# Attention and gated MLP on eight cores: the second block of x in two transfers, and V of its first half ahead of K

## The edit

The transfer of block 1 of x (rows 512 to 1023) becomes two transfers of 256 rows, each with its own semaphore. In the list of units, the V unit of rows 512 to 767 (`('V', 0, 2)`) moves ahead of the K unit of the block (`('K', 0, 1)`), in both roles, and waits for the first of the two transfers; the seven matmuls without a use go ahead of that wait. K of the block waits for the second transfer. On a core of role 0 the Q unit still follows K of the block, and the V unit of rows 768 to 1023 is still last in the list.

```diff
     def _first_units(self):
         if self.role is ROLES[0]:
-            return [('K', 0, 0), ('V', 0, 0), ('V', 0, 1), ('K', 1, 0), ('K', 0, 1), ('Q', 0, 0), ('V', 0, 2),
+            return [('K', 0, 0), ('V', 0, 0), ('V', 0, 1), ('K', 1, 0), ('V', 0, 2), ('K', 0, 1), ('Q', 0, 0),
                     ('V', 0, 3)]
         out = []
         for i in range(7):
-            out += [('K', 0, i), ('V', 0, 2 * i), ('V', 0, 2 * i + 1)]
+            out += [('V', 0, 2), ('K', 0, 1), ('V', 0, 3)] if i == 1 else [('K', 0, i), ('V', 0, 2 * i), ('V', 0, 2 * i + 1)]
             if i == 0:
                 out += [('K', 1, 0), ('Q', 0, 0), ('Q', 0, 1)]
@@ semaphores
+    sem_xh = sem('sem_xh')
@@ tensor_program, project, K
                         if a == 0 and i:
-                            if i == 1:
-                                busy(7)
                             pe.wait_ge(sem_xin[i], 16)
@@ tensor_program, project, V
                         pe.wait_ge(sem_wv[a % 2], 16 * (a // 2 + 1))
+                    if first == 0 and a == 0 and i == 2:
+                        busy(7)
+                        pe.wait_ge(sem_xh, 16)
@@ gpsimd
-            pool.dma_start(x01[:, :, 512:1024], d['x'][1]).then_inc(sem_xin[1], 16)
+            pool.dma_start(x01[:, :, 512:768], d['x'][1][:, :, 0:256]).then_inc(sem_xh, 16)
+            pool.dma_start(x01[:, :, 768:1024], d['x'][1][:, :, 256:512]).then_inc(sem_xin[1], 16)
```

## The computation

```python
Q = jnp.einsum('bse,hed->bhsd', x, Wq) + bq[None, :, None, :]
K = jnp.einsum('bse,hed->bhsd', x, Wk) + bk[None, :, None, :]
V = jnp.einsum('bse,hed->bhsd', x, Wv) + bv[None, :, None, :]
scores = jnp.where(causal[None, None], jnp.einsum('bhsd,bhtd->bhst', Q, K) * scale, -jnp.inf)
o = jnp.einsum('bhst,bhtd->bhsd', jax.nn.softmax(scores, axis=-1), V)
o = jnp.transpose(o, (0, 2, 1, 3)).reshape(x.shape[0], s, H * D)
x = _layernorm(x + o @ Wo + bo)                      # first norm
gate, up = x @ wg.T, x @ wu.T                        # wg, wu, wd: int32 / 127
x = _layernorm(x + (silu(gate) * up) @ wd.T)         # second norm
```

## Where the time went without the edit

| what | value |
|---|---|
| median of 3 runs | 1155.68 us (1154.2 to 1155.7) |
| the profiled execution's own time | 1155.28 us |
| its span on the slowest core (core 1) | 1153.7 us |
| spans of all cores | 1151.1 to 1153.7 us |
| PE (matmul) busy | 1131.8 us, 98% |
| ScalarE busy | 620.7 us, 54% |
| VectorE busy | 366.5 us, 32% |
| chain that ended last | PE 94%, DMA 3%, DVE 1% |

### Its profile

The page is one execution under the profiler, slowest core; times in us unless marked ns, Lnnn a source line. Parts: engine busy times, 40 slices in busy tenths (PEclk is TensorE's granted clock), DMA queues, the critical chain, the costliest instruction groups (busy, mean ns, idle before and its releaser), DMA issues.

```text
span 1153.7 us, 29150 instructions; the slowest of 8 cores (1151.1 to 1153.7 us)
## 1 busy us (share of the span) xinstructions
PE 1131.8 (98%) x11882; PEld 675.7 (59%) x11882; DVE 366.5 (32%) x712; ACT 620.7 (54%) x723; POOL 96.7 (8%) x172
## 2 busy tenths in 40 slices
PE   7999999999999999999999999999999999999997
PEld 3667767767677667777666544444444455555443
DVE  1342232322323223232345664212223332121233
ACT  0039999999999999999999644111110021111100
POOL 4000000000000000001140101111100011110000
PEclk9999999999999999999999999999999999999999
DMA  9952100111000110042578668455420145553011
GB/s 133 159 102 43 25 13 7 34 22 25 12 7 13 25 18 20 7 83 81 118 188 178 130 121 157 73 78 82 79 56 37 55 90 89 82 87 56 19 55 58
DMA packets 51050, 78.33 MB, mean 68 GB/s; under 512 B 20896, under 2 KB 29216, under 8 KB 50016
## 3 DMA queue, kind: packets, MB, share of 16 engines
q0 software_dynamic: 30480, 64.37, 31.5%
q1 hardware_dynamic: 20288, 11.75, 3.8%
q10 hardware_dynamic: 144, 0.26, 0.1%
HBM read 112.80 MB, written 7.86 MB: 105 GB/s over the span
## 4 chain that ended last, share of the span: by engine, by line
PE 94%; DMA 3%; DVE 1%; issue 1%; POOL 1%; ACT 0%; POOLq 0%; DVEq 0%; ACTq 0%
PE ps_s L901 13%; PE ps_s L907 13%; PE bank_o L879 13%; PE ps_s L847 12%; PE ps_s L820 9%; PE ps_u L755 9%; PE ps_u L776 8%; PE ps_u L820 4%; PE ps_u L766 4%; PE ps_u L797 3%; DMA x<-x 3%; PE ps_s L797 1%; PE ps_s L776 1%; PE ps_s L755 1%; ACT PT L947 0%
## 5 line engine op out<-in xcount | busy, mean ns | idle before, releaser
L947 ACT ACTIVATE PT<-ps_s 128x1024 bf16<-128x1024 f32 x546 | 524.9, 1025 | 42.9 <-PE ps_s L847 34.8
L879 PEld LDWEIGHTS bank_o<-V,PT 128*128 128x128 bf16 x4368 | 167.5, 97 | 51.9 <-issue 22.0
L879 PE MATMUL bank_o<-V,PT 128*128 128x65 bf16 x4368 | 190.0, 193 | 0.2 <-DVE PT L1061 0.2
L966 ACT ACTIVATE gs<-ps_s 128x512 bf16<-128x512 f32 (+1 forms) x96 | 54.9, 572 | 225.0 <-PE ps_s L901 224.9
L901 PE MATMUL ps_s<-x1T,wgb 128*128 128x512 bf16 (+1 forms) x768 | 171.2, 366 | 0.0
L907 PE MATMUL ps_s<-x1T,wub 128*128 128x512 bf16 (+1 forms) x768 | 171.2, 366 | 0.0
L847 PE MATMUL ps_s<-Q2T,K2T 64*128 64x256 bf16 (+1 forms) x2964 | 168.8, 243 | 2.0 <-ACT PT L947 1.9
L1083 DVE TENSOR_TENSOR hT<-ps_s,gs 128x512 bf16<-128x512 f32 (+1 forms) x96 | 63.2, 658 | 232.6 <-PE ps_s L907 218.1
L847 PEld LDWEIGHTS ps_s<-Q2T,K2T 64*128 64x128 bf16 x2964 | 98.1, 94 | 43.9 <-issue 29.4
L907 PEld LDWEIGHTS ps_s<-x1T,wub 128*128 128x128 bf16 x768 | 75.1, 98 | 80.4
L755 PE MATMUL ps_u<-x,wk_sb 128*128 128x512 bf16 x464 | 117.4, 380 | 4.2 <-DMA x<-x 3.4
(11 more groups left out here) (66 smaller groups left out, 616.1 us busy)
## 6 DMA issues: line engine op xcount, KB each, us to landing
wgb<-wg POOLq DMA_DIRECT2D x48, 256.0 KB, 4.1
wub<-wu POOLq DMA_DIRECT2D x48, 256.0 KB, 4.9
xq_sb<-bo POOLq DMA_DIRECT2D x15, 512.0 KB, 7.5
xq_sb<-xq POOLq DMA_DIRECT2D x15, 512.0 KB, 12.6
x<-x POOLq DMA_DIRECT2D x7, 1024.0 KB, 38.4
y<-y SPq DMA_DIRECT2D x14, 512.0 KB, 2.7
wd_sb<-wd POOLq DMA_DIRECT2D x6, 1024.0 KB, 11.4
wk_sb<-wk POOLq DMA_DIRECT2D x8, 256.0 KB, 4.2
```

Source lines behind the costliest of these rows:

```text
L879: inst = pe.matmul(ps_o[:, qt, k, :], PT[:, m % NSLOT, k, c:c + 128], V2[:, (p // 2) % 2, kc, 2 * (p % 2) + k, :], start=(kc == 0 and qt = ...
L947: act.activation(PT[:, no % NSLOT], ps_s[no % 3][:], AF.Exp, scale=SCALE).then_inc(sem_exp, 1)
L966: act.activation(gs[:, no % 2, 0:n], ps_s[1 + no % 2][:, 0, 0:n], AF.Silu, scale=1.0 / 127.0).then_inc(sem_silu, 1)
```

## Forecast, written ahead of the run

It took TensorE (98% busy) to bound both roles and odd cores to set the time: 1155.68 + 0.5 us, less a little for fewer cores competing to be slowest, about 1155.9 us, range 1153.6 to 1158.6.

## Measured

Change in run time: +0.24%.

The changed kernel took 1158.19 us (median of 13 runs) where the kernel before took 1156.11 us (13 runs). The ratio is 1.0024, 95% interval 1.0014 to 1.0033: slower by about a quarter of a per cent. The profiled execution took 1159.06 us, and its slowest core (core 3) had a span of 1157.5 us. Three of the 13 runs before and one of the 13 after were 5 to 14% longer, a state in which the cores of a die show a lower granted clock; they count in the medians but in no ratio and in no mean of spans here.

The account below looks back on a forecast made before the run.

Parts of the forecast that it names:

- the 1.75 us of the V unit: Even cores, wait for block 1: V of the first half fills the gap from 26.6 to 28.4 us, saving 1.75 us.
- odd cores were to lose 0.5 us: Odd cores wait 1.59 us for block 3, so the queue's delay of 0.5 us arrives there.
- the odd cores were to set the time: Slowest odd core at 1153.7 us, slowest even one at 1153.3, so little of the even cores' gain is seen.
- the sum: Even cores 1.75 less 0.5, about -1.25 us; odd cores +0.5; the whole kernel about 1155.9 us.
- 0.5 us for the smaller pieces: Transfer of block 1: twice as many pieces of half the size add 0.5 us to its 8.25 us.
- the strongest way to the slower side: Half-size pieces cost nearly as much as whole ones: block 1 up to 8.25 us longer, time up to 1163.9; slower 0.18.
- The length of a block: Queue of x: blocks 1 and 3 land 16.5 us apart on an odd core, so a block takes about 8.25 us.
- The 0.16 us of the odd cores: Odd core's wait for block 1: only 0.16 us can be saved, and the wait for block 3 swallows it.
- its slack on even cores: Even core's wait of 3.51 us for block 1, taken as room for the 0.5 us of smaller pieces.
- every delay of the queue reaches the odd cores at block 3: Odd cores wait 1.59 us for block 3, so any delay of the queue arrives there, put at 0.5 us.

## Afterwards

### Why the prediction was wrong

**What it said.** It forecast next to no change: 1155.9 us for 1155.68. Even cores were to save the 1.75 us of the V unit less 0.5 us, odd cores were to lose 0.5 us, and the odd cores were to set the time. The kernel took 1158.19 us, and 1.0024 times as long as the kernel before. That lies inside the range that was named, 1153.6 to 1158.6 us, but the sum does not lead there.

**The main cause: block 1 lands 2.6 us later behind the transfer ahead of it when it is divided along the rows, and everything behind it in the queue lands later too.** From the landing of the first Q weights to that of the whole block the kernel before took 6.3 us and the changed one 8.9 us. With the two transfers by rows put alone into the kernel before, the order of the units left as it was, it was 8.8 us and the kernel took 1.0040 times as long. With two transfers by features, whose pieces are as long as before, it was 6.6 us and the ratio was 0.9998. With the new order and one transfer it was 6.1 us and the ratio 1.0006. So neither the number of transfers nor the order costs the time: the division along the rows does, which cuts each piece in half. The records of the single pieces agree: a piece of 1 KB took 111 ns and one of 512 bytes 72 ns, so twice as many take 30% more engine time (148 us for 114).

**The step that failed: 0.5 us for the smaller pieces.** The prediction saw that there would be twice as many pieces of half the size, and put 0.5 us on the block for them. It measured 2.6 us. The mechanism had been named, as the strongest way to the slower side, up to 8.25 us for the block, but the term in the sum was set without any row behind it: the trace of before has no transfer of this kind to compare with. The length of a block was read too long as well: 8.25 us was half the time from block 1 to block 3 on core 1, with a transfer of Q weights between them, and the means of eight cores in the same trace are 6.3 us for block 1 and 6.4 us from block 1 to block 2.

The Trainium skill ("DMA: Bandwidth & Descriptors", section "Specifications") puts the least size for full rate at 512 bytes. The pieces here, 1 KB read and 512 bytes written, are not under it, and the block still took two fifths longer (8.9 us for 6.3), so the measurement decides against reading that figure as a promise. The same page of the Trainium skill, section "Why small descriptors are slow (HBM only)", gives about 3 cycles of overhead for each packet beside one cycle for 32 bytes; an estimate from that page is 2 x 35 cycles instead of 67, or 4.5%, 0.3 us. The measured 2.6 us is far above it.

**The V unit: as forecast within the noise, and given back.** On core 0 V of the first half ran at 29.17 us, while the second half was still under way, and the even cores ended 1.3 us earlier with it than with the two transfers alone (1155.1 against 1156.4 us, uncertain by about 0.6 us). The forecast was 1.75 us, and it was read from one core: in the trace of before the even cores waited 3.51, 1.62, 0 and 1.41 us for block 1, and the one without a wait was the slowest even core, so with the landings of before V could not have saved anything there. The 0.16 us of the odd cores was one core's too; the others waited 1.0 to 1.5 us.

**Even cores: what follows a late landing was missing from the sum.** 2.6 less 1.75 is +0.9 us. The mean span of the even cores rose by 2.0 us, from 1153.1 to 1155.1. The traces show where, as means of the four even cores of one execution each. K of the block started 2.1 us later than before (31.8 against 29.7 us), with the 1.75 us of V already done. The second Q unit then waited 1.2 us for block 2, but this is no loss of 1.2 us, since the wait of 1.0 us for ScalarE's exponentials that came soon after it before is nearly gone. And three of the four had a stretch at half the clock, none before the change. At the Q unit near 60 us the lag was 1.7 us (60.0 against 58.3 us), most of the 2.0 us by which the spans of these two executions differ. Core 0, before and after:

```profile
58.65 1.03 PE L766 MATMUL ps_u<-x,wq_sb 128*128 128x256 bf16 x8 [0.28 <-DVE K2T L978]
```
```profile
60.22 1.03 PE L765 MATMUL ps_u<-x,wq_sb 128*128 128x256 bf16 x8 [0.28 <-DVE K2T L980]
```

The prediction took its slack on even cores from the wait at block 1 alone and never asked when the next block was needed.

**Odd cores: the path was right, the size was not.** It was said that every delay of the queue reaches the odd cores at block 3. In the profiled execution all four now wait for it, for 1.3 to 2.2 us, K of block 3 starts 2.2 us later (47.1 against 45.0 us, means of four), and over many executions their mean span rose by 2.3 us (1152.1 to 1154.4). With the two transfers alone and the old order they stood longer at block 1 instead, and in the profiled execution none waited for block 3.

**Which cores set the time.** The prediction took the odd cores, because the one profiled execution had core 1 at 1153.7 and core 4 at 1153.3 us. In 21 executions of the kernel before the slowest core was an even one in 17 and an odd one in 3, with one tie, and the even cores were 1.0 us longer on average. A difference of 0.4 us between two cores of one execution says nothing. With the change the slowest was even in 5 of 12, odd in 5, with two ties.

**The clock: a smaller part, behind the new waits.** In the changed kernel core 4 stood 2.74 us ahead of K, and its eight matmuls then took 3.12 us at a granted clock of 0.50, the lower of the two levels:

```profile
30.83 3.12 PE L754 MATMUL ps_s<-x,wk_sb 128*128 128x512 bf16 x8 [2.74 <-DMA x<-x]
```
```profile
30.00:32.00 2.00, 1.17 (x4) 0.47 (x5) 0.00 (x0) 0.00 (x0) 0.00 (x0) 0.83 1.15 157
32.00:34.00 2.00, 2.00 (x7) 0.80 (x6) 0.00 (x0) 0.00 (x0) 0.00 (x0) 0.50 1.10 157
```

With the Q unit behind it (1.53 us for 1.04) that is a loss of 1.7 us on that core. In this execution cores 2, 6 and 7 lost as much between 32 and 51 us, and before the change no core had a granted clock under 1.00 from 26 to 60 us. Over many executions it is less: by the spans and mean granted clocks of the cores (an estimate), time lost to the clock grew by about 0.4 us on even and 0.3 us on odd cores, of the 2.0 and 2.3 us that the spans grew. With seven idle matmuls put into the wait of K, K took 1.89 us on every core, and the even cores still ended 3.6 us later than before (1156.7 against 1153.1), of which those matmuls can explain 1.67 us at the most. So the late landings make the kernel slower without any help of the clock.

**What stays open.** Why a piece of half the size takes more than half the time, and why the block takes 41% longer to land when its pieces take 30% more engine time, is not settled. Four transfers with pieces of 256 bytes took 8.5 us, no more than two with pieces of 512 bytes, so a fixed time per piece is ruled out. Pieces of half the length and gaps between the stretches that a transfer reads came together in every run; one transfer with short pieces was not tried.

### What to carry to other kernels

Before a transfer is divided so that work can start on its first part, look at which dimension is cut: cutting between the contiguous runs cost nothing that could be measured here, cutting the runs themselves made the block take two fifths longer to land (8.9 us for 6.3). Then follow the queue behind it: what a transfer loses is lost by all that come later, and a block that was never waited for can become the next wait. And take a comparison of cores from many executions, and the wait that is to be filled from every core: here it was 3.51 us on one even core and nothing on another.

### What the hardware showed that was not expected

- The same megabyte took 6.3 us in pieces of 1 KB written, 8.9 us in pieces of 512 bytes (two transfers) and 8.5 us in pieces of 256 bytes (four transfers), from the landing ahead of it to its own. The rate fell where the DMA share did not: on core 0, 114 to 157 GB/s at a share of 1.11 to 1.30, against 165 to 185 GB/s at 1.16 to 1.21. A single piece took 111, 72 and 44 ns.
- A standstill of 3.45 us ahead of K (the two transfers alone, core 0) and one of 3.51 us (the kernel before, core 0) were followed by K at 1.89 us, and those of 2.74 and 1.97 us (the changed kernel, cores 4 and 6) by K at 3.12 and 3.14 us with the granted clock at 0.50. The length of the standstill alone did not tell whether the clock fell.
